# Edge network of a graph kernel: same-source sums per tile of 128 edges, chained scatter-adds between gathers, and a lag of six turns

## The chip, the cores and the metric

The kernel runs on one core of a Trainium2 chip. Its engines are TensorE (PE in the rows), VectorE (DVE), ScalarE (ACT), GpSimd (POOL) and SyncE (SP), which issues plain DMAs. The metric is the device time of one execution in microseconds (us), as the median of the runs.

## The reference

Four graph layers on 100,000 nodes of 128 features and 50,000 edges. Each layer normalises the nodes, computes something per edge, sums it per node and adds it to the nodes. The change touches only the first layer:

```python
def _L0_gnn_ref(x, edge_index, edge_attr, W1, b1, W2, b2):
    row = edge_index[0]
    col = edge_index[1]
    msg = jnp.concatenate([x[row], x[col], edge_attr], axis=-1)
    h = jax.nn.relu(msg @ W1 + b1)
    msg_out = h @ W2 + b2
    out = jax.ops.segment_sum(msg_out, row, num_segments=x.shape[0])
    return out
...
h = jnp.maximum(_layernorm(x, axis=-1), 0.0)
x = x + _L0_gnn_ref(h, edge_index, edge_attr_64, L0_gnn_W1, L0_gnn_b1, L0_gnn_W2, L0_gnn_b2)
```

The sum is by source node (`row`). Edges are sorted by destination, so the sources of neighbouring edges are in no order, and two edges may have the same source anywhere in the list.

## The kernel before

The edge stage (all that is called `mlp` in the code) takes the edges in 98 turns of 512, that is four tiles of 128. Behind it come four passes over windows of nodes (`w_x2`, `w_gcn`, `w_x3`, `w_out`), one for each layer's rest. They begin when the last scatter of the edge stage has landed, and neither the change nor the prediction's steps touch them.

Every engine runs its own program of turns (`run`, L60). In its turn c an engine works on turn c, which the code calls `at(0)` or `new`, and on older ones: `at(3)` is turn c-3. Engines meet at semaphores. The first turns and the last are written out, those between run in a loop that is unrolled by two.

- **GpSimd** (`edge_step`, L608, with 8 tiles and a lag of 5): eight gathers (L615) fetch the source and destination rows of turn c into `rows`, which has two slots, by the indices in `gidx`. Four scatter-adds (L627) then add the messages `mout` of turn c-5 to rows of `x1` in memory, by the indices in `sidx`. A `gate` (L602) holds GpSimd until its semaphores are reached. One stands ahead of the gathers: `gidx` of this turn is written, and `xn` of turn c-2 is made. Two stand ahead of the scatters: the messages and `sidx` are ready, and all scatters of turns before have landed.
- **VectorE** (`mlp_step`, L837), in this order: `gidx` of turn c+1 (L787), the low part of the messages of c-3 (L843), statistics of the rows of c (L798, L802), equalities of c-3 (L816), scale of c (L808, L810), and the leaders of c-3 (`leaders`, L821), which end with `sidx` (L831). Ahead of the leaders it waits until the scatters of turn c-5 and all before have landed, as `sidx` has two slots:

```python
wait_past(dve, mlp.scattered, 64 * (t.n - 1))
leaders(lead, t).then_inc(mlp.sidx_ready, 1)
```

Here `t` is `at(3)`, and each scatter that lands adds 16, each turn 64.

- **ScalarE** (L1235) makes the normalised rows `xn` of c, the hidden values `ehid` of c-2, the copies of turned rows of c-1, and `mout` of c-4.
- **TensorE** (L1445) makes the hidden products of c-2, turns the rows of c-1, sums the messages of equal source for c-4 (`split_sums`, L1435), and makes the messages of c-2.

Edges of equal source must not be added by two scatters at a time, nor twice within one. So the kernel sums before it scatters. The equalities compare the source of each of the 512 edges with that of every other (four tiles by 512 columns, `eq`). TensorE multiplies with them, so that each edge holds the sum over all edges of its source in the turn: 4 output tiles by 4 tiles by 2 halves of the number, 32 products. A leader is an edge with no earlier one of its source in the turn (`rank` counts an earlier one little and a later one much). It scatters to its own row, and all others to a dummy row. Within a turn the four scatters then never meet in a real row, and follow each other without a wait.

The trace leaves digits out of names: `x<-mout,sidx` is a scatter to `x1`, `bank_pair` is `bank[6]` with its neighbour, `in_x_dram` is the input.

Of the kernel before, what the change touches and what calls it, by code (L numbers as in the profile page):

```python
# [6 lines left out]
F32R = mybir.dt.float32r  # L7
I32 = mybir.dt.int32
ALU = mybir.AluOpType
# [8 lines left out]
EDGE_TURNS = -(-E // 512)  # L18
# [41 lines left out]
def run(eng, part, oldest=4):  # L60

    unroll = 4 if part.count == NODE_TURNS else 2
    first = part.lag + oldest
    first += (part.count - first) % unroll

    def turn(const, i=None):
        def at(k):
            if i is None and not 0 <= const - k < part.count:
                return None
            return Turn(i, const - k, 0 if i is None else unroll)  # L70
        part.step(at)

    for c in range(first):
        turn(c)
    with eng.Fori(0, (part.count - first) // unroll) as i:
        for u in range(unroll):
            turn(first + u, i)
    for c in range(part.count, part.count + part.lag):
        turn(c)
# [24 lines left out]
def build(nc, x, src, dst, ea, ew, m1_w1, m1_b1, m1_w2, m1_b2, l1_w, l1_b, g_w1, g_b1, g_w2, g_b2, l3_w, l3_b, out):  # L104
# [11 lines left out]
    with ctx:  # L116
# [4 lines left out]
        x1 = dram("x1", [NR, D])  # L121
# [10 lines left out]
        rank = sb("rank", [128, 4, 512])  # L132
# [444 lines left out]
        def _(pool):  # L577
# [30 lines left out]
            def edge_step(e, of, tiles, rows_read, to, buf, lag, target_set):  # L608

                def step(at):  # L610
                    new, old = at(0), at(lag)
                    if new:
                        gate((e.gidx_ready, new.n + 1), (rows_read, new.n - 1))
                        for s in range(tiles):
                            pool.indirect_dma_start(rows[:, new.slot(), s, :], None, of,  # L615
                                                    bass.IndirectOffsetOnAxis(ap=gidx[:, new.slot(), s:s + 1], axis=0))\
                                .then_inc(e.gathered[new.slot()], 16)
                    if old:
                        gate((e.out_ready, old.n + 1), (e.sidx_ready, old.n + 1))
                        if old.first():  # L620
                            for s, v in target_set:
                                gate((s, v))
                        else:

                            gate((e.scattered, 64 * old.n))
                        for s in range(4):
                            pool.indirect_dma_start(to, bass.IndirectOffsetOnAxis(ap=sidx[:, old.slot(), s:s + 1], axis=0),  # L627
                                                    buf[:, old.slot(), s, :], None, compute_op=ALU.add).then_inc(e.scattered, 16)
                return step, lag
# [10 lines left out]
                            .then_inc(blocks_in, 16)  # L640

            gather_window_blocks()
            step, lag = edge_step(mlp, x, 8, mlp.xn_ready, x1, mout, 5, [(x1_set, 32), (dummies_set, 80)])
            run(pool, Part(EDGE_TURNS, lag, step))

            def whole(flow):

# [34 lines left out]
        def _(dve):  # L682
            V = nc.vector
# [129 lines left out]
            def equalities(t):  # L813

                for s in range(4):
                    ins = V.tensor_scalar(eq[:, t.slot(), s, :].bitcast(F32R).rearrange("q (b k p) -> q b k p", k=2, p=128),  # L816
                                          idx_row[:, t.slot(), :].rearrange("q (b p k) -> q b k p", k=2, p=128),
                                          key[:, t.slot(), s:s + 1], None, ALU.is_equal)
                return ins

            def leaders(steps, t):  # L821

                for s in range(4):
                    steps.inc(V.scalar_tensor_tensor(out=junk[:, s, :], in0=idx_row[:, t.slot(), :],  # L824
                                                     scalar=key[:, t.slot(), s:s + 1], in1=rank[:, s, :],
                                                     op0=ALU.is_equal, op1=ALU.mult, accum_out=cnt[:, s:s + 1]))
                steps.inc(V.tensor_tensor(off[:, :], dummy_f[:, :], key[:, t.slot(), :], ALU.subtract))
                steps.wait()
                steps.inc(V.scalar_tensor_tensor(out=off2[:, :], in0=cnt[:, :], scalar=LATER, in1=off[:, :], op0=ALU.is_ge, op1=ALU.mult))
                steps.wait()  # L830
                return V.tensor_tensor(sidx[:, t.slot(), :], off2[:, :], key[:, t.slot(), :], ALU.add)  # L831

            steps = Steps(dve, mlp.dve, 8 + 1)
            lead = Steps(dve, mlp.dve_lead, 1 + 6)
# [2 lines left out]
            def mlp_step(at):  # L837
                new, t = at(0), at(3)
                if new:
                    set_next_gidx(mlp, new, (src_f, dst_f))  # L840
                if t:
                    dve.wait_ge(msg_high, t.n + 1)
                    V.tensor_tensor(low[:, t.slot(), :, :].bitcast(F32R), by4(bank[5][:, :]), high[:, t.slot(), :, :], ALU.subtract)\  # L843
                        .then_inc(msg_split, 1)
                if new:
                    steps.begin(new)
                    dve.wait_ge(mlp.gathered[new.slot()], 128 * (new.use() + 1))
                    row_stats(steps, 8, lambda s: rows[:, new.slot(), s, :], stats, mv[:, new.slot(), :, :],
                              lambda: t and lead_key(t)).then_inc(mlp.var_ready, 1)
                elif t:  # L850
                    lead_key(t)
                if t:
                    dve.wait_ge(mlp.row_loaded[t.slot()], 16 * (t.use() + 1))
                    wait_past(dve, mlp.summed, t.n - 1)
                    lead.wait()
                    equalities(t).then_inc(mlp.eq_ready, 1)
                if new:
                    scale_and_bias(mlp, steps, new, 8)
                    steps.end()
                if t:  # L860
                    wait_past(dve, mlp.scattered, 64 * (t.n - 1))
                    leaders(lead, t).then_inc(mlp.sidx_ready, 1)
                    dve.wait_ge(mlp.sidx_ready, t.n + 1)
                    dve.sem_inc(mlp.row_read, 1)
                    lead.end()
# [527 lines left out]
        def _(pe):  # L1393
# [51 lines left out]
            def mlp_step(at):  # L1445
                t1, t2, t4 = at(1), at(2), at(4)
                if t2:
                    pe.wait_ge(turned_out, 3 * t2.n + 3)
                    wait_past(pe, hid_out, 2 * t2.n)
                    for c in range(2):  # L1450
                        f = slice(128 * c, 128 * c + 128)
                        T.matmul(bank[3 + c][:, :], w1s[:, f], hTs[:, :], start=True, stop=False)
                        T.matmul(bank[3 + c][:, :], w1d[:, f], hTd[:, :], start=False, stop=False)
                        T.matmul(bank[3 + c][:, :], w1e[:, f], eT[:, :], start=False, stop=True).then_inc(hid_psum, 1)
                if t1:
                    pe.wait_ge(ea_loaded[t1.slot()], 16 * (t1.use() + (2 if last_turn(t1) else 1)))
                    pe.wait_ge(mlp.xn_ready, t1.n + 1)
                    wait_past(pe, turned_out, 3 * t1.n)
                    turn_rows(bank[0], lambda s: xn[:, s, :]).then_inc(turned, 1)
                    turn_rows(bank[1], lambda s: xn[:, 4 + s, :]).then_inc(turned, 1)  # L1460
                    for s in range(4):
                        ins = T.transpose(bank[2][0:64, 128 * s:128 * s + 128], eav[:, t1.slot(), s, :], ident[:, :])
                    ins.then_inc(turned, 1)
                if t4:
                    pe.wait_ge(msg_split, t4.n + 1)
                    pe.wait_ge(mlp.eq_ready, t4.n + 1)
                    wait_past(pe, mlp.out_ready, t4.n)
                    split_sums(bank[6], t4, 4).then_inc(mlp.summed, 1)
                if t2:
                    pe.wait_ge(hid_out, 2 * t2.n + 2)  # L1470
                    wait_past(pe, msg_split, t2.n)
                    for s in range(4):
                        f = slice(128 * s, 128 * s + 128)
                        for c in range(2):
                            T.matmul(bank[5][:, f], ehid[:, c, f], w2c[:, c, :], start=(c == 0), stop=False)  # L1475
                        ins = T.matmul(bank[5][:, f], ones[:, :].bitcast(F32R), bias_split[:, 2, :].bitcast(F32R), start=False, stop=True)
                    ins.then_inc(msg_psum, 1)
# [206 lines left out]
```

## Time and profile before

| | |
|---|---|
| runs | 6614.52 us median of three (6612.17 to 6618.0) |
| profiled execution | 6610.73 us, span of its instructions 6608.9 us |
| busy share of the span | TensorE 83%, VectorE 71%, ScalarE 40%, GpSimd 58% |
| GpSimd, gathers of the edge stage (L615) | 784, 775.6 us |
| GpSimd, scatters of the edge stage (L627) | 392, 639.4 us |
| first gather and last scatter of the edge stage | 254.0 us and 2045.3 us |

The profile is of one execution. A gather's or scatter's time on GpSimd is the time that GpSimd spends on issuing it; the landing is when its data have arrived. The first number of a timeline row is its start, in us from the start of the span. A number in brackets at a row's end is how long the engine was idle ahead of it, and what released it; "issue" stands where the profile shows nothing that it waited for.

### The profile page before, as it was taken

Reading aid. Unit: us, or ns where it says so; the run is one execution under the profiler, and the core shown is the slowest. Engines: PE = TensorE matmul, PEld = TensorE weight load, DVE = VectorE, ACT = ScalarE, POOL = GpSimd, SP = SyncE. Lnnn points to the kernel's source line nnn. Section 1 sums busy time; section 2 is a strip of 40 time slices with the busy share of each in tenths; the row PEclk is TensorE's granted clock in tenths of the full one; section 3 lists DMA queues with packets and bytes.
Section 4 is the critical chain, followed back from the end, with each engine's and each line's share of the span. In section 5 each row is a group of like instructions: output and inputs, shape, how many; then the busy total and the mean of one; then the engine's idle time right before and its main releaser. Section 6 shows DMA issues by size and latency. Waiting matters only on the chain.

```text
span 6608.9 us, 121117 instructions
## 1 busy us (share of the span) xinstructions
PE 5466.3 (83%) x32564; PEld 4240.7 (64%) x32564; DVE 4661.0 (71%) x16048; ACT 2672.6 (40%) x6665; POOL 3839.0 (58%) x3601
## 2 busy tenths in 40 slices
PE   0388888888887999999899999999997777767777
PEld 0256555555555666666677777777776667656666
DVE  7244444444446999999777777777776888878888
ACT  0233333333333666666422222222222333368777
POOL 1577777777775444444433333333325777767776
PEclk9988888888888999999999999999999999989999
DMA  9533333333334555555422222222225777756666
GB/s 210 171 67 65 65 65 65 65 65 65 66 66 98 165 163 166 165 163 166 134 82 80 83 82 80 83 81 81 83 76 171 243 244 245 242 166 183 182 181 173
DMA packets 571151, 841.65 MB, mean 127 GB/s; under 512 B 177675, under 2 KB 255929, under 8 KB 570297
## 3 DMA queue, kind: packets, MB, share of 16 engines
q1 hardware_dynamic: 411846, 557.30, 27.1%
q0 software_dynamic: 158336, 232.35, 17.2%
q10 hardware_dynamic: 915, 51.38, 2.3%
q8 instruction: 22, 0.36, 0.0%
q14 instruction: 32, 0.26, 0.0%
HBM read 555.73 MB, written 336.12 MB: 135 GB/s over the span
## 4 chain that ended last, share of the span: by engine, by line
PE 34%; POOL 20%; issue 17%; DVE 17%; DMA 9%; ACT 2%; DVEq 1%; POOLq 0%; SPq 0%; ACTq 0%
PE bank L1526 11%; PE bank L1531 10%; POOL x L627 8%; POOL rows L615 7%; POOL rows L659 5%; PE bank_pair L1598 4%; DMA rows<-x,wgidx 3%; DMA x<-mout,sidx 2%; DVE eq L1056 2%; DVE stats L798 2%; DVE nstats L798 2%; DMA rows<-z,wgidx 2%; PE bank L1637 2%; PE bank L1566 2%; DVE nt L1090 2%
## 5 line engine op out<-in xcount | busy, mean ns | idle before, releaser
L659 POOL DMA_INDIRECT rows<-x,wgidx x1176 | 1162.7, 989 | 785.4 <-ACT xn L1226 456.8
L659 POOL DMA_INDIRECT rows<-h,wgidx x588 | 589.5, 1003 | 1138.5 <-DVE wgidx L1043 972.3
L1056 DVE TENSOR_SCALAR eq<-node_no,win_key 128x512 fp32r<-128x512 f32 x2352 | 1011.8, 485 | 13.1 <-PE bank_pair L1591 6.6
L615 POOL DMA_INDIRECT rows<-in_x_dram,gidx x784 | 775.6, 989 | 285.7 <-issue 223.5
L798 DVE BATCH_NORM_STATS2 stats<-rows 128x6 f32<-128x128 f32 x1960 | 426.3, 280 | 596.5 <-DMA rows<-in_x_dram,gidx 534.2
L1591 PE MATMUL bank_pair<-rows,eq 128*128 128x128 f32 x4704 | 582.5, 282 | 222.7 <-DMA rows<-z,wgidx 125.2
L659 POOL DMA_INDIRECT rows<-z,wgidx x588 | 612.5, 1042 | 250.3 <-issue 163.1
L1526 PE MATMUL bank<-gw,nhid 128*128 128x128 f32 x6272 | 732.6, 275 | 1.8 <-issue 1.8
L627 POOL DMA_INDIRECT x<-mout,sidx x392 | 639.4, 1631 | 137.5 <-issue 117.9
L1526 PEld LDWEIGHTS bank<-gw,nhid 128*128 128x128 f32 x6272 | 715.8, 192 | 3.0 <-issue 3.0
L1591 PEld LDWEIGHTS bank_pair<-rows,eq 128*128 128x128 f32 x4704 | 550.0, 195 | 255.1 <-issue 254.1
L1531 PE MATMUL bank<-nT,gw 128*128 128x512 f32 x1568 | 705.5, 593 | 0.7 <-ACT nT L1345 0.7
L1220 ACT ACTIVATE sd<-mv,eps_c 128x3 f32<-128x3 f32 (+1 forms) x490 | 143.4, 293 | 1304.1 <-DVE mv L802 1302.1
L1566 PE MATMUL bank<-eq,xw 128*128 128x512 f32 x1176 | 569.8, 622 | 117.6 <-DVE xw L1081 79.3
L1475 PE MATMUL bank<-w2c,ehid 128*128 128x128 f32 x1568 | 367.9, 398 | 280.7 <-ACT ehid L1245 280.7
L1305 ACT ACTIVATE nhid<-bank,gb 128x512 f32<-128x512 f32 x392 | 269.3, 687 | 784.5 <-PE bank L1531 784.5
L1226 ACT ACTIVATE xn<-rows,nmr,rstd 128x128 f32<-128x128 f32 x1372 | 558.2, 491 | 0.5 <-DVE nmr L810 0.5
L1000 DVE TENSOR_SCALAR nhid<-bank,gb 128x512 f32<-128x512 f32 x392 | 294.2, 751 | 364.6 <-PE bank L1531 343.4
L824 DVE SCALAR_TENSOR_TENSOR junk<-idx_row,key,rank 128x512 f32<-128x512 f32 x392 | 271.6, 749 | 343.5 <-DMA x<-mout,sidx 343.5
L1475 PEld LDWEIGHTS bank<-w2c,ehid 128*128 128x128 f32 x1568 | 321.6, 285 | 293.6 <-ACT ehid L1245 293.6
L1637 PE MATMUL bank<-eq,halves 128*128 128x512 f32 x1176 | 329.5, 416 | 218.2 <-DVE halves L1185 218.2
L1560 PE MATMUL bank<-bias_split,ones 128*128 128x128 f32 x1568 | 480.8, 307 | 0.0
(155 smaller groups left out, 10965.0 us busy)
## 6 DMA issues: line engine op xcount, KB each, us to landing
na<-x SPq DMA_DIRECT2D x392, 256.0 KB, 3.1
x<-nt SPq DMA_DIRECT2D x196, 256.0 KB
h<-no SPq DMA_DIRECT2D x196, 256.0 KB
na<-h SPq DMA_DIRECT2D x196, 256.0 KB, 3.0
z<-no SPq DMA_DIRECT2D x196, 256.0 KB
na<-z SPq DMA_DIRECT2D x196, 256.0 KB, 2.7
nb<-x SPq DMA_DIRECT2D x196, 256.0 KB, 3.4
x<-no SPq DMA_DIRECT2D x196, 256.0 KB
```

The source lines that it names most:

```text
L615: pool.indirect_dma_start(rows[:, new.slot(), s, :], None, of, bass.IndirectOffsetOnAxis(ap=gidx[:, new.slot(), s:s + 1], axis=0))\
L627: pool.indirect_dma_start(to, bass.IndirectOffsetOnAxis(ap=sidx[:, old.slot(), s:s + 1], axis=0), buf[:, old.slot(), s, :], None, compute_ ...
L659: pool.indirect_dma_start(rows4(t)[:, s, :], None, of, bass.IndirectOffsetOnAxis(ap=wgidx[:, t.slot(4), s:s + 1], axis=0))\
L798: steps.inc(V.bn_stats(st[:, s, :], rows_of(s)))
L1056: ins = V.tensor_scalar(eq[:, t.slot(), s, :].bitcast(F32R), node_no[:, :], win(win_key, t)[:, s:s + 1], None, ALU.is_equal)
L1226: ins = S.activation(to[:, s, :], of[:, s, :], func, bias=nmr[:, t.slot(), s:s + 1], scale=rstd[:, t.slot(), s:s + 1])
L1475: T.matmul(bank[5][:, f], ehid[:, c, f], w2c[:, c, :], start=(c == 0), stop=False)
L1526: ins = T.matmul(bank[5][:, f], nhid[:, c, f], gw2[:, c, :], start=(c == 0), stop=(c == 3))
L1531: T.matmul(bank[1 + c][:, :], gw1[:, 128 * c:128 * c + 128], of, start=True, stop=True).then_inc(ghid_psum, 1)
L1560: ins = T.matmul(bank[2 + t.slot()][:, f], ones[:, :].bitcast(F32R), bias_split[:, bias, :].bitcast(F32R), start=False, stop=True)
L1566: ins = T.matmul(bank[t.slot()][:, :], of[:, s, :], eq[:, t.slot(), s, :], start=(s == 0), stop=(s == TILES - 1))
L1591: ins = T.matmul(to[:, f], eq[:, t.slot(), s, f], rows4(t)[:, s, :], start=(s == 0), stop=(s == TILES - 1))
```

## The change

Three things change in the edge stage, and nothing outside it.

1. Sums and leaders are made per tile of 128 edges. The equalities compare the 128 edges of a tile with each other (`tile_row` picks those columns, two elements apart, as a tile holds every second edge of a block of 256). TensorE makes 4 tiles by 2 halves, 8 products instead of 32. The leaders compare 128 columns instead of 512.
2. Two tiles of one turn may now hold the same source. So the scatters of a turn are chained: each waits until the one before it has landed, and two gathers of the new turn are issued ahead of each.
3. The scatters stand six turns behind the gathers instead of five. The waits of VectorE and ScalarE for `mlp.scattered` are not changed.

```diff
--- before.py
+++ after.py
@@ -640,8 +640,27 @@
                             .then_inc(blocks_in, 16)
 
             gather_window_blocks()
-            step, lag = edge_step(mlp, x, 8, mlp.xn_ready, x1, mout, 5, [(x1_set, 32), (dummies_set, 80)])
-            run(pool, Part(EDGE_TURNS, lag, step))
+            def mlp_step(at):
+
+                new, old = at(0), at(6)
+                if new:
+                    gate((mlp.gidx_ready, new.n + 1), (mlp.xn_ready, new.n - 1))
+                for s in range(4):
+                    if new:
+                        for k in (2 * s, 2 * s + 1):
+                            pool.indirect_dma_start(rows[:, new.slot(), k, :], None, x,
+                                                    bass.IndirectOffsetOnAxis(ap=gidx[:, new.slot(), k:k + 1], axis=0))\
+                                .then_inc(mlp.gathered[new.slot()], 16)
+                    if old and s == 0:
+                        gate((mlp.out_ready, old.n + 1), (mlp.sidx_ready, old.n + 1))
+                        if old.first():
+                            gate((x1_set, 32))
+                            gate((dummies_set, 80))
+                    if old:
+                        gate((mlp.scattered, 64 * old.n + 16 * s))
+                        pool.indirect_dma_start(x1, bass.IndirectOffsetOnAxis(ap=sidx[:, old.slot(), s:s + 1], axis=0),
+                                                mout[:, old.slot(), s, :], None, compute_op=ALU.add).then_inc(mlp.scattered, 16)
+            run(pool, Part(EDGE_TURNS, 6, mlp_step))
 
             def whole(flow):
 
@@ -824,11 +843,34 @@
                     steps.inc(V.scalar_tensor_tensor(out=junk[:, s, :], in0=idx_row[:, t.slot(), :],
                                                      scalar=key[:, t.slot(), s:s + 1], in1=rank[:, s, :],
                                                      op0=ALU.is_equal, op1=ALU.mult, accum_out=cnt[:, s:s + 1]))
+                return leader_rows(steps, t)
+
+            def leader_rows(steps, t):
+
                 steps.inc(V.tensor_tensor(off[:, :], dummy_f[:, :], key[:, t.slot(), :], ALU.subtract))
                 steps.wait()
                 steps.inc(V.scalar_tensor_tensor(out=off2[:, :], in0=cnt[:, :], scalar=LATER, in1=off[:, :], op0=ALU.is_ge, op1=ALU.mult))
                 steps.wait()
                 return V.tensor_tensor(sidx[:, t.slot(), :], off2[:, :], key[:, t.slot(), :], ALU.add)
+
+            def tile_row(t, s):
+
+                b, k = divmod(s, 2)
+                return idx_row[:, t.slot(), :].rearrange("q (b p k) -> q b k p", k=2, p=128)[:, b, k, :]
+
+            def tile_equalities(t):
+
+                for s in range(4):
+                    ins = V.tensor_scalar(eq[:, t.slot(), s, 0:128].bitcast(F32R), tile_row(t, s), key[:, t.slot(), s:s + 1], None, ALU.is_equal)
+                return ins
+
+            def tile_leaders(steps, t):
+
+                later = rank[:, 0, 0:256].rearrange("q (p k) -> q k p", k=2)[:, 0, :]
+                for s in range(4):
+                    steps.inc(V.scalar_tensor_tensor(out=junk[:, s, 0:128], in0=tile_row(t, s), scalar=key[:, t.slot(), s:s + 1], in1=later,
+                                                     op0=ALU.is_equal, op1=ALU.mult, accum_out=cnt[:, s:s + 1]))
+                return leader_rows(steps, t)
 
             steps = Steps(dve, mlp.dve, 8 + 1)
             lead = Steps(dve, mlp.dve_lead, 1 + 6)
@@ -853,13 +895,13 @@
                     dve.wait_ge(mlp.row_loaded[t.slot()], 16 * (t.use() + 1))
                     wait_past(dve, mlp.summed, t.n - 1)
                     lead.wait()
-                    equalities(t).then_inc(mlp.eq_ready, 1)
+                    tile_equalities(t).then_inc(mlp.eq_ready, 1)
                 if new:
                     scale_and_bias(mlp, steps, new, 8)
                     steps.end()
                 if t:
                     wait_past(dve, mlp.scattered, 64 * (t.n - 1))
-                    leaders(lead, t).then_inc(mlp.sidx_ready, 1)
+                    tile_leaders(lead, t).then_inc(mlp.sidx_ready, 1)
                     dve.wait_ge(mlp.sidx_ready, t.n + 1)
                     dve.sem_inc(mlp.row_read, 1)
                     lead.end()
@@ -1465,7 +1507,11 @@
                     pe.wait_ge(msg_split, t4.n + 1)
                     pe.wait_ge(mlp.eq_ready, t4.n + 1)
                     wait_past(pe, mlp.out_ready, t4.n)
-                    split_sums(bank[6], t4, 4).then_inc(mlp.summed, 1)
+                    for s in range(4):
+                        for part in (low, high):
+                            ins = T.matmul(bank[6][:, 128 * s:128 * s + 128], eq[:, t4.slot(), s, 0:128].bitcast(F32R), part[:, t4.slot(), s, :].bitcast(F32R),
+                                           start=(part is low), stop=(part is high))
+                    ins.then_inc(mlp.summed, 1)
                 if t2:
                     pe.wait_ge(hid_out, 2 * t2.n + 2)
                     wait_past(pe, msg_split, t2.n)
```

On GpSimd the names are those of the program, a gather is `rows<-in_x_dram,gidx` and a scatter `x<-mout,sidx`; a wait belongs to the instruction that stands behind the gate. One turn before, with the first row of the next:

```order
L615 DMA rows<-in_x_dram,gidx 128x128 [waits mlp_gidx_ready,mlp_xn_ready]
L615 DMA rows<-in_x_dram,gidx 128x128 x7
L627 DMA x<-mout,sidx 100864x128 [waits mlp_out_ready,mlp_sidx_ready,mlp_scattered]
L627 DMA x<-mout,sidx 100864x128 x3
L615 DMA rows<-in_x_dram,gidx 128x128 [waits mlp_gidx_ready,mlp_xn_ready]
```

The same turn now, on GpSimd (lines are those of the changed file):

```order
L651 DMA rows<-in_x_dram,gidx 128x128 [waits mlp_gidx_ready,mlp_xn_ready]
L651 DMA rows<-in_x_dram,gidx 128x128
L661 DMA x<-mout,sidx 100864x128 [waits mlp_out_ready,mlp_sidx_ready,mlp_scattered]
L651 DMA rows<-in_x_dram,gidx 128x128 x2
L661 DMA x<-mout,sidx 100864x128 [waits mlp_scattered]
L651 DMA rows<-in_x_dram,gidx 128x128 x2
L661 DMA x<-mout,sidx 100864x128 [waits mlp_scattered]
L651 DMA rows<-in_x_dram,gidx 128x128 x2
L661 DMA x<-mout,sidx 100864x128 [waits mlp_scattered]
L651 DMA rows<-in_x_dram,gidx 128x128 [waits mlp_gidx_ready,mlp_xn_ready]
```

The instructions are the same in number. The scatters moved between the gathers, three of them have gained a wait, and the last instruction of a turn is a scatter as before.

On VectorE, the end of a turn and the start of the next, now (`junk` and `cnt` take the leaders' sums):

```order
L871 SCALAR_TENSOR_TENSOR junk,cnt<-idx_row,key,rank 128x128 [waits mlp_scattered]
L871 SCALAR_TENSOR_TENSOR junk,cnt<-idx_row,key,rank 128x128 x3
L850 TENSOR_TENSOR off<-dummy_f,key 128x4
L852 SCALAR_TENSOR_TENSOR off<-cnt,off 128x4 [waits mlp_dve_leader_steps]
L854 TENSOR_TENSOR sidx<-off,key 128x4 [waits mlp_dve_leader_steps]
L806 TENSOR_SCALAR gidx<-src_f 128x4 [waits mlp_sidx_ready,mlp_loaded1]
L806 TENSOR_SCALAR gidx<-dst_f 128x4
```

The order is that of before, with 128 columns in place of 512 in the first two rows; `gidx` stands behind the leaders and their wait in both.

## Rows read from the trace of the kernel before

**Rows 1.** Windows: start:end, length; busy (count) of PE, PEld, DVE, ACT, POOL; clock, DMA, GB/s.

```profile
307.80:1991.10 1683.30, 1402.59 (x7121) 999.90 (x7120) 775.07 (x3464) 647.16 (x1495) 1343.75 (x1115) 0.88 0.36 65
1991.10:2046.90 55.80, 38.50 (x219) 29.92 (x217) 20.50 (x62) 11.73 (x23) 31.72 (x20) 0.78 0.30 35
2046.90:6608.90 4562.00, 3988.04 (x25088) 3189.84 (x25088) 3708.43 (x11968) 1991.14 (x5096) 2364.69 (x2352) 0.98 0.48 147
```

**Rows 2.** Lines 615 and 627: count, ns min/median/max, first and last start; landing.

```profile
L615 POOL DMA_INDIRECT rows<-in_x_dram,gidx x784: 940/947/1345, 254.0 to 1982.4; - x196
...
L627 POOL DMA_INDIRECT x<-mout,sidx x392: 1553/1592/1853, 317.1 to 2045.3; - x196
...
DMA to landing us min/median/max: 3.2/3.4/5.0
```

**Rows 3.** Timeline of one turn, GpSimd and VectorE: start, length, instruction, [idle before <- releaser].

```profile
1011.21 1.57 POOL L627 DMA_INDIRECT x<-mout,sidx  x1 [0.30 <-issue]
...
1013.08 1.01 POOL L615 DMA_INDIRECT rows<-in_x_dram,gidx  x1 [0.30 <-issue]
...
1014.39 0.96 POOL L615 DMA_INDIRECT rows<-in_x_dram,gidx  x1 [0.30 <-issue]
1014.61 0.75 DVE L824 SCALAR_TENSOR_TENSOR junk<-idx_row,key,rank 128x512 f32<-128x512 f32 x1 [3.64 <-DMA x<-mout,sidx]
...
1015.66 1.19 POOL L615 DMA_INDIRECT rows<-in_x_dram,gidx  x1 [0.30 <-issue]
...
1017.30 0.15 DVE L827 TENSOR_TENSOR off<-dummy_f,key 128x4 f32<-128x4 f32 x1
...
1017.69 0.16 DVE L831 TENSOR_TENSOR sidx<-off,key 128x4 int32<-128x4 f32 x1
...
1018.63 0.17 DVE L787 TENSOR_SCALAR gidx<-src_f 128x4 int32 x1 [0.78 <-DVE sidx L831]
...
1018.74 0.17 DVE L787 TENSOR_SCALAR gidx<-dst_f 128x4 int32 x1
...
1023.50 1.63 POOL L627 DMA_INDIRECT x<-mout,sidx  x1 [0.30 <-issue]
...
1031.28 1.01 POOL L615 DMA_INDIRECT rows<-in_x_dram,gidx  x1 [0.30 <-issue]
```

**Rows 4.** Waits in the full turns: us in total, times, longest.

```profile
DVE junk L824 <- DMA x<-mout,sidx: 325.8, 92, 3.7
...
DVE gidx L787 <- DVE sidx L831: 47.9, 93, 0.8
```

**Rows 5.** Timeline where the scatters begin.

```profile
317.12 1.65 POOL L627 DMA_INDIRECT x<-mout,sidx  x1 [0.30 <-issue]
...
326.29 0.75 DVE L824 SCALAR_TENSOR_TENSOR junk<-idx_row,key,rank 128x512 f32<-128x512 f32 x1 [2.44 <-DMA x<-mout,sidx]
```

**Rows 6.** Groups by line: busy us, mean ns of one | idle before.

```profile
L1441 PE MATMUL bank_pair<-halves,eq 128*128 128x128 f32 x3136 | 372.1, 277 | 0.8 <-ACT mout L1233 0.8
...
L824 DVE SCALAR_TENSOR_TENSOR junk<-idx_row,key,rank 128x512 f32<-128x512 f32 x392 | 271.6, 749 | 343.5 <-DMA x<-mout,sidx 343.5
...
L816 DVE TENSOR_SCALAR eq<-idx_row,key 128x512 fp32r<-128x512 f32 x392 | 162.0, 476 | 0.4
...
L706 DVE SCALAR_TENSOR_TENSOR eq<-list_f,first_node,ones 112x448 fp32r<-112x448 f32 x197 | 121.4, 681 | 3.7 <-DVE eq L706 3.7
```

**Rows 7.** Timeline where the edge stage begins.

```profile
252.99 0.16 DVE L787 TENSOR_SCALAR gidx<-dst_f 128x4 int32<-128x4 f32 x1
...
254.02 0.97 POOL L615 DMA_INDIRECT rows<-in_x_dram,gidx  x1 [45.43 <-DVE gidx L787]
```

**Rows 8.** Timeline of GpSimd in the last turns, scatters alone.

```profile
2025.86 1.56 POOL L627 DMA_INDIRECT x<-mout,sidx  x1 [0.30 <-issue]
2029.93 1.56 POOL L627 DMA_INDIRECT x<-mout,sidx  x1 [2.52 <-DMA x<-mout,sidx]
...
2045.32 1.56 POOL L627 DMA_INDIRECT x<-mout,sidx  x1 [0.30 <-issue]
```

## The prediction

> **What bounds the kernel now.** I read the share of the span by stage first. The edge stage keeps GpSimd busy for 1343.8 of the 1683.3 us of its full turns, and TensorE, VectorE and ScalarE for less or with their own waits between [rows 1]. The four passes behind it take 4562.0 us and are not touched. Then the durations: a gather takes 947 ns, a scatter-add 1592 ns, and the scatter's data are in memory 3.4 us after its start [rows 2]. Then the order of time of one turn: eight gathers and four scatters follow each other with 0.30 us between any two, and the first gather of one turn (1013.08) and of the next (1031.28) are 18.20 us apart [rows 3]. Over the window, 1683.3 us for 93 turns is 18.10 us a turn [rows 1]. GpSimd waits for nobody there: it is the bound of this stage, by its own work.
>
> The wait to look at is another engine's. VectorE ends its turn with the leaders (L824). Their first instruction waits until old scatters have landed, because `sidx` has two slots: 325.8 us in 92 turns, 3.5 us a turn [rows 4]. In the rows of one turn the last scatter starts at 1011.21, the leaders at 1014.61, `sidx` at 1017.69, and only then VectorE begins its next turn, whose first work is `gidx` at 1018.63 [rows 3]. Now count turns. VectorE's turn c makes the leaders of c-3 and waits for the scatters of c-5. Those are issued by GpSimd in its turn c, since the lag is 5. The `gidx` that follows is that of turn c+2. GpSimd needs it only at the start of its turn c+2, at 1031.28: it was ready 12 us earlier. The start of the stage confirms the count: the first scatter (317.12) stands in turn 5, and the first leaders that wait for one run at 326.29 [rows 5], when GpSimd, at 1.9 us a scatter, has left turn 5's four behind and is in turn 6. The chain of waits names `gidx` as what released a gather about once in two turns, but the gathers so named are the fifth of a turn, 0.3 us behind their neighbour like all others; the code has no gate there, so I take this for coincidence.
>
> **Part 1: lag 6.** GpSimd now issues the scatters of c-5 in its turn c+1. VectorE's wait value is not changed. So in turn c VectorE stands before the leaders until the last scatter of GpSimd's turn c+1 has landed. That scatter is the last instruction of the turn, and the next thing that GpSimd wants is the `gidx` of c+2, which VectorE writes behind those leaders. The 12 us of slack are gone, and a ring closes once per turn: last scatter, landing, leaders, `gidx`, first gather. Everything queued behind the gate on GpSimd (eight gathers, four scatters) stands still in it.
>
> **Part 2: the length of the ring.** From the first gather of a turn to the start of its last scatter lie eight gathers, three scatters and eleven gaps. A gather right behind a scatter takes 1.01 us, the next 0.96 [rows 3]; scatters take 1.63, as the one at 1023.50: 4 x (1.01 + 0.96) + 3 x 1.63 + 11 x 0.30 = 16.1 us. Then:
> - start of the last scatter to start of the leaders: 1014.61 - 1011.21 = 3.4 us [rows 3].
> - four leader sums of 128 instead of 512 elements. They start 0.67 us apart now (1014.61 to 1017.30 is 2.69 for four) [rows 3]. The same operation takes 681 ns at 448 columns and 749 at 512 [rows 6], 1.06 ns a column, so 384 columns fewer save 0.41: about 0.27 each, 1.1 for four. Bounds: 0.17 each if all of it scaled, 0.67 if the two-element step through both inputs ate the gain. I take 0.27, as the equalities at L816 read with the same step and take 476 ns for 512 columns [rows 6], less than one a column.
> - three small operations to the end of `sidx`: 1017.30 to 1017.85, 0.55 us [rows 3]; then 0.5 us of idle (47.9 us in 93 turns [rows 4]) and two writes of `gidx`, 0.28 us [rows 3].
> - end of `gidx` to the first gather: the one place where GpSimd really waits for it. The first `gidx` of the stage ends at 253.15, the gather starts at 254.02: 0.87 us [rows 7]. Bounds 0.78 (a gate on a landing, below) and 1.2, as inside the loop the gate's values are computed first.
>
> Together 16.1 + 3.4 + 1.1 + 0.55 + 0.5 + 0.28 + 0.87 = 22.8 us a turn. Without the stall it would be 16.1 + 1.57 + 0.30 = 18.0, so GpSimd idles some 4.8 us more ahead of each first gather.
>
> The 3.4 us are completion, and spreading the scatters does not shorten it. The Trainium skill, DMA: Bandwidth & Descriptors, section "Anatomy of one DMA — SWDGE (gpsimd) path", puts some 2 us of fixed cost on every transfer, most of it the receipt of the write before the semaphore moves; by its fit 64 KB would land after an estimated 2.15 us, and my sum below would be about 320 instead of 461. The trace has this very transfer, so 3.4 stands.
>
> **Part 3: the chained gates.** Scatter s waits for scatter s-1 to land. Two gathers lie between: 1.63 + 1.01 + 0.96 + 3 x 0.30 = 4.5 us from start to start. What a gate needs is seen in the tail, where the first scatter of a turn waits for the last of the turn before: 2025.86 to 2029.93, 4.1 us [rows 8]. So within a full turn these gates cost nothing, with 0.4 us to spare; their cover is the two gathers. Three gates more per turn, all passed, cost nothing either: a gap is 0.30 us with or without one (1031.28 has one, 1014.39 none [rows 3]). In the tail the cover is missing: six turns of scatters alone are 24 x 4.1 = 98.4 us. Nothing else is slower there: five turns took 55.8 us before [rows 1].
>
> **Part 4: less work beside the bound.** TensorE loses 24 of 32 products per turn, and the 32 take 3.8 us (372.1 us in 98 turns [rows 6]); it is busy 15.1 us of 18.1 now [rows 1] and would be some 12.3 of 22.8. Half of what VectorE saves, the equalities (four of 476 ns [rows 6]), is off the path; the leaders' share is counted above. Both engines save time that nothing waits for. With a granted clock as in the tail (0.78 instead of 0.88 [rows 1]) TensorE still fits. ScalarE's `mout` of c-4 waits for the scatters of c-6, which by then have landed, and its `xn` is wanted a whole turn later. SP's row loads follow the leaders and are wanted two turns later. All of this I cost at nothing; the cover is the longer turn itself.
>
> **The sum.** Turn 6 can begin where turn 5's scatters began, 317.1 [rows 5]. 91 turns of 22.8 are 2074.8; the last full turn reaches its last scatter after 16.1; the tail adds 98.4. The last scatter starts at 317.1 + 2074.8 + 16.1 + 98.4 = 2506.4 instead of 2045.3 [rows 8]: 461 us later, and all behind it moves with it. The profiled execution took 6610.7 us (span 6608.9, the end of the last window [rows 1]), 3.8 below the median of the three runs; from the median, 6614.5 + 461 = **7075 us**, 7.0% slower.
>
> **Rivals.**
> - *Gates that bind* (0.10). Scatters land later with gathers queued between them. For: the slowest landing is 5.0 us [rows 2], and the spare time is only 0.4 us. Against: the median is 3.4 right behind other scatters too. From a landing of 3.7 on, it decides. At 4.2 each of three spacings grows by 0.5 and the ring by 0.8: 2.3 x 91 + 24 x 0.8 = 230 us more, about 7300.
> - *No stall* (0.05): the leaders' wait does not reach GpSimd, because I have miscounted a turn, so that the lag change is not what it seems. Then turns take 18.0: 317.1 + 91 x 18.0 + 16.1 + 98.4 = 2069.6, 24 us later than now, 6639.
> - *VectorE off GpSimd's back* (0.03), the other side: no stall, and wide VectorE operations no longer stretch gathers and scatters. For: a gather beside the leaders takes 1.19 us (at 1015.66) [rows 3], against a median of 0.947 [rows 2]. It decides if every gather comes to 0.945 and every scatter to 1.585: 17.54 a turn, 317.1 + 91 x 17.54 + 15.9 + 98.4 = 2027.5, 18 us earlier, 6597. Against: the 1.01 behind a scatter has no VectorE operation beside it, and there are four such gathers now. The Trainium skill, SBUF — State Buffer, section "Who interferes with whom", has these operations take a port from GpSimd and block it for their whole length, which speaks for this rival; but that gather lost 0.24 us here beside operations of 0.75 [rows 3], so the rows bear out a third of it.
>
> **How the numbers follow.** The forecast has 0.82, the rivals 0.10, 0.05 and 0.03. The ring's bounds are -0.9 us (narrower sums at 0.17, gate at 0.78, gathers all at 0.95) and +2.0 (sums at 0.67, gate at 1.2): times 91, 6993 to 7257. Both ends need every bound at once, so the range for 8 in 10 is 6980 to 7190, the lower end kept for a shorter landing. About 0.2% is what a measurement can tell from no change: faster 0.03, same 0.02 (between the last two rivals), slower 0.95.
>
> **What would show it.** Right: the first gather of each turn idle for about 5 us and released by `gidx`; leaders that start right as a scatter lands, at about the start of GpSimd's idle time plus 1.5; a turn of 22.8 us; scatters 4.5 us apart in a turn and 4.1 in the tail; other passes as before. Wrong: 0.30 us ahead of each first gather (no stall), scatters with idle time ahead of them inside a turn (gates that bind), or leader sums that stay near 0.7 us.

## The result

The changed kernel takes 7088.1 us (median of four runs, 7086.7 to 7092.4), the kernel before 6615.1 in the same comparison. The ratio is 1.0716, with a 95% interval of 1.0698 to 1.0735: it is 7.2% slower, 473 us. The forecast was 7075.

The profiled execution of the changed kernel has a span of 7090.5 us. Its windows, with the columns of [rows 1], are the full turns, the tail of scatters alone, and what is behind:

```profile
314.40:2408.50 2094.10, 1178.18 (x4810) 781.70 (x4808) 530.53 (x3391) 636.85 (x1472) 1317.47 (x1104) 0.74 0.28 52
2408.50:2512.50 104.00, 28.97 (x128) 20.25 (x128) 17.01 (x99) 15.04 (x29) 37.30 (x24) 0.65 0.20 24
2512.50:7090.50 4578.00, 3994.76 (x25088) 3188.13 (x25088) 3719.28 (x11968) 1991.53 (x5096) 2376.39 (x2353) 0.98 0.48 146
```

The full turns are 92 now and stand in 2094 us instead of 1683 for 93 [rows 1]. GpSimd is busy in them for 1317 us instead of 1344, so the growth is all idle time. TensorE's mean granted clock fell from 0.88 to 0.74 in this stage, and its busy time by 16%.

The waits in the full turns name the place (us in total, times, longest), to be held against [rows 4]:

```profile
DVE junk L871 <- DMA x<-mout,sidx: 1477.8, 91, 17.3
...
POOL rows L651 <- DVE gidx L806: 466.3, 91, 5.5
...
DVE gidx L806 <- DVE sidx L854: 47.5, 91, 0.8
```

GpSimd's first gather waits for `gidx` in each of 91 turns, 5.1 us on average. In the kernel before, no gather of these turns stood idle for longer than the usual 0.3 us. VectorE's wait ahead of the leaders grew from 3.5 to 16 us a turn, and now it matters. One turn of the changed kernel, in order of time (start, length, engine), as in [rows 3]:

```profile
999.34 0.98 POOL L651 DMA_INDIRECT rows<-in_x_dram,gidx  x1 [4.97 <-DVE gidx L806]
...
1001.89 1.67 POOL L661 DMA_INDIRECT x<-mout,sidx  x1 [0.30 <-issue]
...
1006.40 1.63 POOL L661 DMA_INDIRECT x<-mout,sidx  x1 [0.30 <-issue]
...
1010.89 1.65 POOL L661 DMA_INDIRECT x<-mout,sidx  x1 [0.30 <-issue]
...
1015.40 1.62 POOL L661 DMA_INDIRECT x<-mout,sidx  x1 [0.30 <-issue]
1018.82 0.35 DVE L871 SCALAR_TENSOR_TENSOR junk<-idx_row,key,rank 128x128 f32<-128x128 f32 x1 [16.26 <-DMA x<-mout,sidx]
...
1019.91 0.16 DVE L850 TENSOR_TENSOR off<-dummy_f,key 128x4 f32<-128x4 f32 x1
...
1020.31 0.16 DVE L854 TENSOR_TENSOR sidx<-off,key 128x4 int32<-128x4 f32 x1
1020.70 0.34 SPq L484 DMA_DIRECT2D idx_row<-src_pad  x1
1021.25 0.17 DVE L806 TENSOR_SCALAR gidx<-src_f 128x4 int32 x1 [0.78 <-DVE sidx L854]
...
1021.36 0.17 DVE L806 TENSOR_SCALAR gidx<-dst_f 128x4 int32 x1
...
1022.42 0.98 POOL L651 DMA_INDIRECT rows<-in_x_dram,gidx  x1 [5.40 <-DVE gidx L806]
```

From the first gather (999.34) to the start of the last scatter (1015.40) are 16.06 us. The leaders start 3.42 later, need 1.09, `sidx` 0.56, then 0.78 idle (0.52 in the mean), `gidx` 0.28, and 0.89 after its end the next turn's first gather starts. The scatters stand 4.5 us apart, with 0.30 us ahead of each: their gates are open when GpSimd gets there. A leader sum takes 348 ns now, and they follow each other every 0.27 us (count, ns min/median/max), against 749 in [rows 6]:

```profile
L871 DVE SCALAR_TENSOR_TENSOR junk<-idx_row,key,rank x392: 343/348/402, 297.6 to 2482.2; 128x128 f32<-128x128 f32 x196
```

The start of the scatters, as in [rows 5]. Turn 6 has no stall, turn 7 the first one:

```profile
314.40 0.94 POOL L651 DMA_INDIRECT rows<-in_x_dram,gidx  x1 [1.09 <-issue]
...
330.41 1.62 POOL L661 DMA_INDIRECT x<-mout,sidx  x1 [0.30 <-issue]
336.79 0.98 POOL L651 DMA_INDIRECT rows<-in_x_dram,gidx  x1 [4.75 <-DVE gidx L806]
```

And the tail, as in [rows 8], with SP's row load between (its row merges two loads, issued at 2412.09 and 2431.50):

```profile
2406.87 1.62 POOL L661 DMA_INDIRECT x<-mout,sidx  x1 [0.30 <-issue]
...
2411.03 1.57 POOL L661 DMA_INDIRECT x<-mout,sidx  x1 [2.54 <-DMA x<-mout,sidx]
...
2412.09 19.75 SPq L484 DMA_DIRECT2D idx_row<-src_pad  x2
...
2416.55 1.55 POOL L661 DMA_INDIRECT x<-mout,sidx  x1 [3.94 <-DMA x<-mout,sidx]
...
2420.65 1.55 POOL L661 DMA_INDIRECT x<-mout,sidx  x1 [2.55 <-DMA x<-mout,sidx]
2426.38 1.55 POOL L661 DMA_INDIRECT x<-mout,sidx  x1 [4.18 <-DMA x<-mout,sidx]
```

### The profile page after: what moved, and what is told of

It reads as the page before. It is cut to its first block, busy times and chain, and to the rows that moved or that the text cites. A ratio compares the mean times of both kernels' runs of the same rounds, so it can differ in the third digit from the quotient of the medians.

```text
span 7090.5 us, 116972 instructions
## 1 busy us (share of the span) xinstructions
PE 5245.9 (74%) x30212; PEld 4016.1 (57%) x30212; DVE 4426.8 (62%) x16048; ACT 2672.8 (38%) x6665; POOL 3835.9 (54%) x3601
## 4 chain that ended last, share of the span: by engine, by line
PE 34%; issue 24%; POOL 17%; DVE 13%; DMA 10%; ACT 1%; DVEq 1%; POOLq 0%; ACTq 0%; SPq 0%
PE bank L1572 10%; PE bank L1577 10%; POOL rows L678 6%; POOL rows L651 6%; DMA x<-mout,sidx 6%; PE bank_pair L1644 4%; PE bank L1612 3%; POOL x L661 3%; DMA rows<-x,wgidx 2%; DVE eq L1098 2%; DMA rows<-z,wgidx 2%; PE bank L1605 1%; DVE stats L817 1%; PE bank L1683 1%; DVE nstats L817 1%
## 5 line engine op out<-in xcount | busy, mean ns | idle before, releaser
L651 POOL DMA_INDIRECT rows<-in_x_dram,gidx x784 | 758.4, 967 | 723.0 <-DVE gidx L806 512.0
L1521 PE MATMUL bank<-w2c,ehid 128*128 128x128 f32 x1568 | 410.2, 431 | 926.8 <-ACT ehid L1287 925.3
L871 DVE SCALAR_TENSOR_TENSOR junk<-idx_row,key,rank 128x128 f32<-128x128 f32 x392 | 114.7, 348 | 1547.9 <-DMA x<-mout,sidx 1547.9
L1521 PEld LDWEIGHTS bank<-w2c,ehid 128*128 128x128 f32 x1568 | 359.1, 316 | 940.5 <-ACT ehid L1287 938.7
```

Source lines behind the costliest of these rows:

```text
L651: pool.indirect_dma_start(rows[:, new.slot(), k, :], None, x, bass.IndirectOffsetOnAxis(ap=gidx[:, new.slot(), k:k + 1], axis=0))\
```

## The experiments

Times are medians; "turn" is the distance of the last scatters of the first and the last full turn, divided by the turns between (91, or 92 for the lag of five): 22.82 us in the changed kernel, (2406.87 - 330.41) / 91. The kernel before took 6615.1 us beside e1 to e4 and 6617.5 beside e5 to e8, so a difference between the two groups holds to some 2 us.

**e1_gidx_early: take `gidx` out of the ring.**

```diff
@@ VectorE, ahead of the stage @@
 set_gidx(mlp, 0, 0, (src_f, dst_f))
+set_gidx(mlp, 1, 1, (src_f, dst_f))
@@ VectorE, mlp_step @@
 if new:
-    set_next_gidx(mlp, new, (src_f, dst_f))
...
     scale_and_bias(mlp, steps, new, 8)
     steps.end()
+    set_gidx(mlp, new.n + 2, new.slot(), (src_f, dst_f))
```

> The changed kernel, lag 6 and chained gates kept; only the gather indices are written earlier on VectorE: those of turn c+2 right behind the scale of turn c, where the gathers of turn c are known to have landed, so ahead of the leaders and their wait (the first two turns' indices ahead of the stage). Theory (a ring last scatter, landing, leaders, gidx, first gather): the idle 4.9 us ahead of each first gather vanish, a turn takes 18.0 us in place of 22.85, 91 x 4.85 = 441 us less than the changed kernel, about 6645. Rival A (the chained gates, or the gathers between scatters, make the turn long): about 7088, unchanged. Rival B (another ring behind this one, such as xn of two turns before): between, over 6700.

Measured: 6745.8 us, ratio to before 1.0199 (1.0182 to 1.0216), 342 us less than the changed kernel; turn 19.08 us. The stall ahead of the first gather is gone: in the waits of GpSimd `gidx` no longer stands, and the gathers have their usual gap. But another wait does (us in total, times, longest):

```profile
POOL x L661 <- DMA x<-mout,sidx: 115.5, 89, 1.7
```

So the ring was the larger part. The time is 100 us over the theory's 6645, and this row says where: once a turn a scatter waits for the one ahead of it, 1.3 us. One such turn, in order of time:

```profile
1004.34 0.35 DVE L871 SCALAR_TENSOR_TENSOR junk<-idx_row,key,rank 128x128 f32<-128x128 f32 x1 [12.34 <-DMA x<-mout,sidx]
...
1005.37 1.65 POOL L661 DMA_INDIRECT x<-mout,sidx  x1 [0.30 <-issue]
...
1006.21 0.34 SPq L484 DMA_DIRECT2D idx_row<-src_pad  x1
...
1007.12 0.38 SPq L498 DMA_DIRECT2D eav<-in_edge_attr_dram  x1
...
1010.80 1.63 POOL L661 DMA_INDIRECT x<-mout,sidx  x1 [1.25 <-DMA x<-mout,sidx]
```

The scatter behind that of 1005.37 starts only at 1010.80, 5.43 us later instead of 4.5. SP's two loads are issued 0.84 and 1.75 us behind its start, and VectorE's leaders run beside it. Which of these does it is the question of e5 to e7.

**e2_lag6_alone: the lag without the rest.**

```diff
-step, lag = edge_step(mlp, x, 8, mlp.xn_ready, x1, mout, 5, [(x1_set, 32), (dummies_set, 80)])
+step, lag = edge_step(mlp, x, 8, mlp.xn_ready, x1, mout, 6, [(x1_set, 32), (dummies_set, 80)])
```

> The kernel before, with the lag of its scatters set to 6 and nothing else: sums over all 512 edges, no chained gates, eight gathers and then four scatters. Theory: the same ring closes, and is longer by the wide leaders: 15.9 us from the first gather to the last scatter's start, then 3.4 + 2.69 + 0.55 + 0.5 + 0.28 + 0.87 = 8.3, so 24.2 us a turn in place of 18.1, 91 x 6.1 = 555 us more than before, about 7170. Rival A (the chained gates or the interleaving cost the time): about 6615, as before.

Measured: 7197.4 us, ratio 1.0875 (1.0857 to 1.0893); turn 24.45 us. With no chained gate in it, the kernel is slower than the changed one. Last scatter, landing, wide leaders, `gidx` and first gather stand in the same ring:

```profile
1015.77 1.55 POOL L627 DMA_INDIRECT x<-mout,sidx  x1 [0.30 <-issue]
1019.19 0.75 DVE L824 SCALAR_TENSOR_TENSOR junk<-idx_row,key,rank 128x512 f32<-128x512 f32 x1 [15.48 <-DMA x<-mout,sidx]
...
1021.89 0.16 DVE L827 TENSOR_TENSOR off<-dummy_f,key 128x4 f32<-128x4 f32 x1
...
1023.33 0.17 DVE L787 TENSOR_SCALAR gidx<-dst_f 128x4 int32 x1
...
1024.45 1.01 POOL L615 DMA_INDIRECT rows<-in_x_dram,gidx  x1 [7.13 <-DVE gidx L787]
```

So the lag alone makes a loss of this size, 582 us, and the narrower leaders give back 1.6 us of it a turn.

**e3_lag5: the change without the lag.**

```diff
-new, old = at(0), at(6)
+new, old = at(0), at(5)
...
-run(pool, Part(EDGE_TURNS, 6, mlp_step))
+run(pool, Part(EDGE_TURNS, 5, mlp_step))
```

> The changed kernel with the lag of its scatters set back to 5; per-tile sums, chained gates and two gathers between scatters stay. Theory: the gidx ring is open, since the scatters that the leaders wait for come a turn earlier. But the last gather of a turn now starts 14.8 us into it, its landing starts VectorE's statistics, and ScalarE makes mout of c-4 only behind them, 5.9 us after the statistics' start, while the first scatter of the next turn wants it 2.5 us into that turn: a second ring of 2.5 + 5.9 + 0.9 + 12.2 = 21.5 us a turn, GpSimd idle some 3.5 us ahead of each first scatter, about 6955. Rival (the lag is the whole cost and mout comes in time): 18.0 us a turn, about 6640. Rival A (the gates cost the time): about 7070, one turn of tail less.

Measured: 7006.2 us, ratio 1.0585 (1.0567 to 1.0602); turn 21.86 us. Going back to five does not win the time back, because the interleaved order has a ring of its own:

```profile
1005.66 1.65 DVE L817 BATCH_NORM_STATS2 stats<-rows 128x6 f32<-128x128 f32 x8 [11.46 <-DMA rows<-in_x_dram,gidx]
...
1007.63 0.95 POOL L651 DMA_INDIRECT rows<-in_x_dram,gidx  x1 [0.30 <-issue]
...
1010.99 0.59 ACT L1275 ACTIVATE mout<-bank_pair 128x512 f32<-128x512 f32 x1
...
1013.65 1.63 POOL L661 DMA_INDIRECT x<-mout,sidx  x1 [5.08 <-issue]
```

VectorE's statistics start as the last gather of the turn ahead lands, `mout` ends at 1011.58, and the first scatter of the turn starts at 1013.65 with 5.08 us of idle time, which the view puts down to nothing; by the code its gate wants `mout`. It opens 2.1 us after `mout` has ended, not 0.9 as assumed; why it takes longer than the gate on `gidx` was not tried. With a lag of six this ring has a turn more, and with scatters behind all gathers (the kernel before) the last gather comes early.

**e4_leaders_twice: more work in the ring.**

```diff
+for s in range(4):
+    steps.inc(V.scalar_tensor_tensor(out=junk[:, s, 128:256], in0=tile_row(t, s), scalar=key[:, t.slot(), s:s + 1], in1=later,
+                                     op0=ALU.is_equal, op1=ALU.mult, accum_out=cnt2[:, s:s + 1]))
```

> The changed kernel, with the four leader sums of each turn run twice (the first four into a spare accumulator that nobody reads). Theory: each lies in the ring with its 0.27 us, 1.1 us a turn, 91 x 1.08 = 98 us more, about 7186. Rival A (gates, GpSimd's own work): VectorE waits most of each turn, so nothing, 7088.

Measured: 7179.7 us, 92 over the changed kernel; turn 23.92, 1.10 us more. VectorE waits some 16 us of each turn for a landing, and still four more sums, 0.27 us apart (1.08 us), cost 1.10.

**e5_row_load_twice: more of the suspected load.**

```diff
 load_idx_row(mlp, src_pad, at(1))
+wait_past(sp, spare_in[at(1).slot()], 16 * at(1).use())
+sp.dma_start(idx_spare[:, at(1).slot(), :], src_pad[bass.ds(at(1).n * 512, 512)].rearrange("(a n) -> a n", a=1).to_broadcast([128, 512]))\
+    .then_inc(spare_in[at(1).slot()], 16)
```

> The kernel of e1_gidx_early, with each turn's row of sources (256 KB from memory to all partitions) loaded a second time into a spare buffer that nobody reads. e1 came out 100 us over its forecast: one scatter of each turn lands 4.65 instead of 3.4 us after its start, and the gate behind it waits 1.25 us; SP issues the row load (1006.21) and the attributes (1007.12) just behind that scatter's start (1005.37). Theory (the loads share the DMA engines with that scatter and push its landing back by about their own length): a second load adds as much again, some 1.25 us a turn, 91 x 1.25 = 114 us over e1, about 6860. Rival (VectorE's leaders beside that scatter hold it up, the loads do nothing): 6745, as e1.

Measured: 6895.2 us, 149 over e1; turn 20.63, 1.55 more. VectorE's work is that of e1, so what is added comes from the load.

```profile
1018.61 1.63 POOL L666 DMA_INDIRECT x<-mout,sidx  x1 [0.30 <-issue]
...
1019.54 0.33 SPq L486 DMA_DIRECT2D idx_row<-src_pad  x1
1019.98 0.37 SPq L509 DMA_DIRECT2D idx_spare<-src_pad  x1
...
1021.00 0.38 SPq L500 DMA_DIRECT2D eav<-in_edge_attr_dram  x1
...
1025.89 1.63 POOL L666 DMA_INDIRECT x<-mout,sidx  x1 [3.11 <-DMA x<-mout,sidx]
```

The next scatter starts 7.28 us after this one; in e1 it was 5.43.

**e6_attributes_tiny: less of the other load.**

```diff
-sp.dma_start(to, of.rearrange("(b p j) -> p b j", b=2, p=128)).then_inc(ea_loaded[t.slot()], 16)
+sp.dma_start(to[:, 0, 0:2], of.rearrange("(b p j) -> p b j", b=2, p=128)[:, 0, 0:2]).then_inc(ea_loaded[t.slot()], 16)
```

> The kernel of e1_gidx_early, with the load of edge attributes cut from 128 KB to 8 bytes a partition in all turns but the last, the rest of the buffer left at zero, so the attributes are left out of the messages. Theory (both loads push the scatter's landing back, by their bytes): a third of the 1.25 us goes, 91 x 0.4 = 36 us less than e1, about 6710. Rival (the row load, first of the two, does it alone): 6745, as e1. Rival (VectorE's leaders): 6745.

This kernel leaves the edge attributes out of the messages of all turns but the last. Measured: 6714.7 us, 31 less than e1; turn 18.77, 0.31 less. The attributes have a share, the row load most of it.

**e7_loads_timed: the same loads at another moment.**

```diff
 if at(0):
+    wait_past(sp, mlp.scattered, 64 * (at(0).n - 5) + 32)
+    sp.sem_inc(sp_gates, 1)
     load_attributes(at(0))
 if at(1):
+    wait_past(sp, mlp.scattered, 64 * (at(1).n - 3) + 16)
+    sp.sem_inc(sp_gates, 1)
     load_idx_row(mlp, src_pad, at(1))
```

> The kernel of e1_gidx_early, whole, with SP's two loads of a turn held until a scatter has landed: the row load of turn t until the first scatter of turn t-3 has, the attributes of turn n until the second scatter of turn n-5 has. Each load then starts about 1 us ahead of the next scatter, in the 1.1 us in which no scatter is in flight. Theory (the loads delay a scatter only where their data and its data move together): the gates stop waiting, a turn of 18.0 us, 91 x 0.9 to 1.05 = 80 to 95 us less than e1, about 6660. Rival (any place collides with some scatter, as one is in flight 3.4 of 4.5 us): 6745 or more, with the wait ahead of another scatter of the turn.

Measured: 6655.0 us, ratio 1.0054 (1.0037 to 1.0070), 91 less than e1; turn 18.12. The same bytes leave the scatters 4.5 us apart when the row load is issued 0.8 us ahead of one scatter's start and the attributes 0.7 us ahead of the next one's:

```profile
1007.51 1.63 POOL L665 DMA_INDIRECT x<-mout,sidx  x1 [0.30 <-issue]
...
1011.20 0.35 SPq L484 DMA_DIRECT2D idx_row<-src_pad  x1
...
1012.00 1.64 POOL L665 DMA_INDIRECT x<-mout,sidx  x1 [0.30 <-issue]
...
1015.82 0.38 SPq L498 DMA_DIRECT2D eav<-in_edge_attr_dram  x1
...
1016.51 1.64 POOL L665 DMA_INDIRECT x<-mout,sidx  x1 [0.31 <-issue]
...
1021.00 1.62 POOL L665 DMA_INDIRECT x<-mout,sidx  x1 [0.30 <-issue]
```

VectorE's leaders still run where they ran in e1, so they were not the cause. The run also puts the two loads beside different scatters, but in e6, with next to nothing of the attributes, the row load behind the start still made the next scatter late (1012.33 to 1017.70, 5.4 us).

e4's tail shows a third moment. The longer leaders put the row load 2.1 us behind a scatter's start there, and the next scatter is not late:

```profile
2513.02 1.57 POOL L662 DMA_INDIRECT x<-mout,sidx  x1 [2.65 <-DMA x<-mout,sidx]
...
2515.17 0.34 SPq L485 DMA_DIRECT2D idx_row<-src_pad  x1
...
2517.09 1.55 POOL L662 DMA_INDIRECT x<-mout,sidx  x1 [2.50 <-DMA x<-mout,sidx]
```

All 24 spacings of that tail are 3.95 to 4.28 us; it took 99.1 us, the changed kernel's 104.1. The packets in the traces show what differs. A scatter with nothing beside it (2416.55 in the changed kernel) moves its packets 2.0 to 3.0 us behind its start. With a row load issued 1.06 us behind the start (2411.03) the load's packets move from 2.25 to 4.0 and the scatter's from 3.0 to 4.5. In e7 (1012.00) the load's are through by 2.25, in e4 (2513.02) they begin at 3.0, and the scatter's end at about 3.0 in both, as alone. So a load delays a scatter where the packets of both move at the same time.

With `gidx` early and the loads timed, the whole change runs at the turn that GpSimd's own work gives. What is left of the loss is 38 us. The last scatter starts at 2081.0, 35.7 us later than before [rows 8]: the full turns are as long as there, but the tail's six chained turns take 100.2 us (1980.80 to 2080.97), and before its five took 56.0.

**e8_no_gathers_between: the cover taken away.**

```diff
 for s in range(4):
-    if new:
-        for k in (2 * s, 2 * s + 1):
+    if new and s == 0:
+        for k in range(8):
```

> The kernel of e1_gidx_early with all eight gathers of a turn ahead of its four chained scatters, so that nothing covers the landings. Theory (a gate opens 4.1 us after the start of the scatter ahead of it): 8 gathers and their gaps 10.0, three spacings of 4.1, the last scatter 1.57 and a gap 0.3: 24.2 us a turn in place of 18.9 to 19.1, 91 x 5.2 = 475 us over e1, about 7215. Rival (the two gathers cover nothing, the chain's wait is elsewhere): 6745.

Measured: 7250.0 us, 504 over e1; turn 24.55. A chained scatter now waits about 2.5 us for the one ahead, 4.1 from start to start; 15 of the 276 in the full turns take some 5 us, most of them like the third row here, with no wait that the view names:

```profile
1011.59 1.63 POOL L661 DMA_INDIRECT x<-mout,sidx  x1 [0.30 <-issue]
...
1015.70 1.58 POOL L661 DMA_INDIRECT x<-mout,sidx  x1 [2.48 <-DMA x<-mout,sidx]
1020.74 1.56 POOL L661 DMA_INDIRECT x<-mout,sidx  x1 [3.46 <-issue]
```

What makes those 15 late stays open. Putting the gathers between is worth 5.5 us a turn against e1, and 6.4 against e7: in the turn above SP's loads (1004.66 and 1005.57) come among the gathers, where no scatter is in flight, so e1's 1.08 us for them are not in it.

## Why the prediction was right, and where it was not

- **The ring (parts 1 and 2): right.** 22.8 us a turn were forecast, 22.82 measured, and term by term: 16.1 and 16.06, 3.4 and 3.42, 1.1 and 1.09, 0.55 and 0.56, 0.5 and 0.52, 0.28 and 0.28, 0.87 and 0.89. That it is this ring and not the gates is shown by e1 (`gidx` out of it: -342 us), e2 (the lag alone: as slow) and e4 (work into it: 1.08 us cost 1.10). The ring's lower bound was added up wrongly (its three parts make 0.8 us a turn, not 0.9), and the range did not rest on it.
- **"The 3.4 us are completion" (part 2): the figure was right, the account of it was not.** From the last scatter's start to the leaders it stayed at 3.42 us although the scatters stood 4.5 us apart. But a lone scatter's packets move 2.0 to 3.0 us behind its start (2416.55), so most of the 3.4 us passes before its data move, and some 0.4 behind them. The Trainium skill (DMA: Bandwidth & Descriptors, "Anatomy of one DMA — SWDGE (gpsimd) path") puts most of a transfer's fixed cost into the receipt of the last write; the trace does not agree for this scatter-add. The Trainium skill's fit in that section, by which 64 KB would take an estimated 2.15 us, is short of these 3.42, counted from the scatter's start on GpSimd.
- **The chained gates (part 3): right inside the turn, 5.7 us short in the tail.** Inside, 0.30 us stand ahead of nearly every scatter. The tail was put at 24 x 4.1 = 98.4 us and took 104.1 (2406.87 to 2510.96). Of its 24 spacings 20 are 4.0 to 4.2 us, and four are 5.3 to 5.7. Three of these have a row load issued 1.0 to 1.1 us behind the scatter's start (2412.09, 2431.50, 2449.22). The fourth, 2420.65 to 2426.38, has no load of SP's beside it. The trace has one packet there beside the scatter's own, a load of instructions (0.02 MB, at 2423.6), and the scatter's last four packets move 1 us behind its others; e1, e6 and e8 show the same at this place. No run tried it, so the cause stays open.
- **"SP's row loads ... cost at nothing" (part 4): the step that missed.** It looked only at when the loads are wanted, not at what they share. In the changed kernel they fall into the stall, where no scatter is in flight (1020.70 in the turn above), so they cost only the three spacings of the tail, some 4 us. The stall hid them: with the ring open (e1) they and the attributes cost 1.08 us a turn, 100 us. e5, e6 and e7 show that it is the loads, and the packets show that they do it by moving at the same time as a scatter's data.
- **No stall means 18.0 us a turn: right**, as e7's 18.12. The 17.5 of the rival in which VectorE no longer stretches gathers and scatters was not seen.
- **The start and the rest of the sum.** The first full turn reached its last scatter at 330.4, forecast 333.2. With the turns and the tail the last scatter came at 2511.0, forecast 2506.4. The passes behind, from their first gather to the end of the span, took 4575.2 us, against 4559.3 before. The prediction had no change there. So the profiled execution ended 20.5 us later than the sum, 15.9 of them in the passes; the medians differ from the forecast by only 13, as the profiled execution was 4 us over its kernel's median and that of before 4 us under its own. In the experiments, where the code of the passes is the same too, they took between 4563.9 (e4) and 4581.4 (e7). What moves them stays open, as one execution of each kernel was profiled.
- **Leaving TensorE out was right**, though its granted clock went to 0.74, below the 0.78 that part 4 allowed for: in the full turns `gidx` is the only thing that GpSimd is seen waiting for.

No version here beats the kernel before. The full turns of e7 are as long as its own, and a chained tail costs some 100 us where the kernel before needs 56; less work on VectorE and TensorE buys nothing while GpSimd is the bound.

## What to carry to other kernels

A lag between two engines is part of every ring that passes through both: before moving one, write down for each wait with a fixed count which turn of the other engine it now points to, and what stands behind it on its own engine. Work that has slack (here, writing the next indices) should not stand behind a wait that has none. When a stall is removed, look at what it was hiding, and when transfers are chained, look at what else moves data at the same time as each link.

## What the runs showed of the hardware

- The scatter chained behind a scatter-add of 128 rows (64 KB) started 4.1 us after it when the first was alone, 5.4 when a 256 KB and a 128 KB load were issued 0.8 and 1.8 us behind the first one's start, and 7.3 with a second 256 KB load. Issued 0.8 us ahead of the start (256 KB) or 0.7 ahead (128 KB), each beside a scatter of its own, the loads cost nothing, and a 256 KB load issued 2.1 us behind it cost nothing either.
- A lone scatter-add's packets moved 2.0 to 3.0 us behind its start on GpSimd; its landing came some 3.4 us behind it.
- Gathers issued between scatter-adds did not delay their landing by more than the 0.4 us that the chain had to spare: 4.5 us from start to start, with no wait.
- GpSimd started 0.8 us after a landing that it waited for, 0.9 us after `gidx`, and 2.1 us after `mout` in the turn of e3 above.
